# Router-weight transposes, down biases and category bias in the expert stage of a two-layer block, on one core

**Trace summary.** The page is one execution under the profiler, slowest core; times in us unless marked ns, Lnnn a source line. Parts: engine busy times, 40 slices in busy tenths (PEclk is TensorE's granted clock), DMA queues, the critical chain, the costliest instruction groups (busy, mean ns, idle before and its releaser), DMA issues. The chain is left out here.

```text
span 509.2 us, 9865 instructions
## 1 busy us (share of the span) xinstructions
PE 410.1 (81%) x3489; PEld 322.4 (63%) x3489; DVE 380.8 (75%) x709; ACT 234.1 (46%) x421; POOL 174.8 (34%) x149
## 2 busy tenths in 40 slices
PE   2596884999998596008997985999999999999992
PEld 0465673687666342006475774888888978888882
DVE  6958998566465768989337888498778797798775
ACT  2299881632133259854269992342222242242220
POOL 6576774059595100000834663300211212101001
PEclk9998987879898799555999996999999999999997
DMA  8300001100111111200022210000000000000000
GB/s 330 157 1 1 1 3 44 37 0 28 47 42 41 43 46 52 61 22 1 0 58 59 58 37 4 1 3 0 1 1 2 0 2 1 1 22 1 22 22 21
DMA packets 20636, 16.23 MB, mean 32 GB/s; under 512 B 2288, under 2 KB 19056, under 8 KB 20208
## 3 DMA queue, kind: packets, MB, share of 16 engines
q1 hardware_dynamic: 20592, 15.64, 9.4%
HBM read 14.58 MB, written 1.05 MB: 31 GB/s over the span
## 5 line engine op out<-in xcount | busy, mean ns | idle before, releaser
L1513 ACT ACTIVATE arena<-PS,small 128x512 f32<-128x512 f32 x64 | 44.0, 688 | 115.5 <-PE PS L1438 115.5
L1453 PE MATMUL PS<-t_moe,arena 128*128 128x128 f32 x512 | 69.3, 278 | 1.3 <-DVE arena L1621 1.2
L1453 PEld LDWEIGHTS PS<-t_moe,arena 128*128 128x128 f32 x512 | 64.4, 191 | 8.4 <-DVE arena L1621 4.7
L1621 DVE SCALAR_TENSOR_TENSOR arena<-PS,t_moe,arena 128x512 f32<-128x512 f32 x64 | 48.0, 750 | 25.2 <-issue 19.2
L1641 DVE SCALAR_TENSOR_TENSOR arena<-PS,arena 128x128 f32<-128x128 f32 x192 | 53.7, 342 | 3.8 <-PE PS L1453 3.7
L1436 PE MATMUL PS<-mod_high,powers 128*128 128x512 f32 x128 | 55.7, 435 | 0.0
L1438 PE MATMUL PS<-mod_high,powers 128*128 128x512 f32 x128 | 50.4, 394 | 0.0
L1437 PE MATMUL PS<-mod_low,powers 128*128 128x512 f32 x128 | 50.0, 391 | 0.0
L1550 POOL TENSOR_TENSOR arena<-arena 128x512 f32<-128x512 f32 x8 | 8.3, 1042 | 108.4 <-DVE arena L1651 108.4
L436 PE MATMUL PS<-arena 128*128 128x128 f32 x256 | 37.0, 291 | 10.5 <-POOL arena L538 10.5
L436 PEld LDWEIGHTS PS<-arena 128*128 128x128 f32 x256 | 36.0, 206 | 14.4 <-ACT arena L490 8.8
(11 more groups left out here) (296 smaller groups left out, 899.1 us busy)
## 6 DMA issues: line engine op xcount, KB each, us to landing
chosen<-w_subject SPq DMA_DIRECT2D x64, 64.0 KB, 1.8
chosen<-w_category SPq DMA_DIRECT2D x40, 64.0 KB, 1.8
t_moe<-moe_w SPq DMA_DIRECT2D x1, 1625.5 KB, 12.3
spare<-w_category SPq DMA_DIRECT2D x24, 64.0 KB, 1.8
X<-x_fm SPq DMA_DIRECT2D x1, 1024.0 KB, 4.8
chosen<-x_tm SPq DMA_DIRECT2D x1, 1024.0 KB, 7.4
out<-arena SPq DMA_DIRECT2D x4, 256.0 KB, 2.3
t_attn<-attn SPq DMA_DIRECT2D x2, 321.5 KB, 8.2
```

The source lines that it names most:

```text
L1453: ins = pe.matmul(to[:, t * P:(t + 1) * P], HH[u % 3][:, t * P:(t + 1) * P], w, start=k >= 2 or (k == 0 and t == 0), stop=k >= 2, skip_gro ...
L1513: act.activation(SB[u % 3], bank(2 + u % 2), ACT.Silu, bias=gbias[:, k:k + 1]).then_inc(mo["s"], 1)
L1621: dve.scalar_tensor_tensor(HH[u % 3], bank(u % 2), bias, SB[u % 3], ALU.add, ALU.mult).then_inc(mo["hh"], 1)
```

**Starting point.**

- median of 3 runs: 508.82 us (508.31 to 509.75)
- time of the profiled execution: 511.14 us
- span of its profile: 509.2 us
- TensorE busy: 410.1 us (81%)
- TensorE weight loads: 322.4 us (63%)
- VectorE busy: 380.8 us (75%)
- ScalarE busy: 234.1 us (46%)
- GpSimd busy: 174.8 us (34%)
- 360 to 400 us: TensorE, VectorE busy of 40.00 us: 40.00, 31.29 us
- 360 to 480 us: granted TensorE clock: 1.00

**Reference program.**

```python
def _L1_cond2_ref(x, cat_ids, W, b):
    selected_W = W[cat_ids]
    selected_b = b[cat_ids]
    return jnp.einsum('bti,bio->bto', x, selected_W) + selected_b[:, None, :]

def _L1_ffn_ref(x, ...):
    for j in range(C):                                   # C = 2
        gate = (xf @ router_W[j] + router_b[j]) / TEMP
        _, ids = jax.lax.top_k(gate + gate_bias[j], TOPK)
        sel = (ids[:, :, None] == jnp.arange(E)[None, None, :]).any(axis=1)
        weights = jax.nn.softmax(jnp.where(sel, gate, -jnp.inf), axis=-1)
        h = jnp.einsum('nh,ehi->eni', xf, exp_Wup) + exp_bup[:, None, :]
        h = jax.nn.silu(jnp.einsum('eni,eij->enj', h, exp_Wg) + exp_bg[:, None, :]) * h
        eo = jnp.einsum('eni,eih->enh', h, exp_Wdown) + exp_bdown[:, None, :]
        combined = jnp.einsum('ne,enh->nh', weights, eo)
        ...                                              # shared expert: share_out, with share_bdown
        y = xf + combined + share_out
        xf = y * jax.lax.rsqrt(jnp.mean(y * y, axis=-1, keepdims=True) + EPS) * norm_w[j]
```

**Change tried.** Weights for a tile now stand 32 columns apart, so that one transpose takes all four tiles of a chunk (128 columns) at once. The down biases stand four times along the rows, each masked to one tile's columns, so that one product with 512 columns serves the chunk in place of four with 128. This product works on rounded operands in one pass: the weights and the biases are each held as a high and a low part in separate rows. VectorE makes the masked biases once, in the subject stage, and three more small operations for the weights of each router group. In the category stage the bias comes into the tile by a product of the one-hot rows with the bias rows, one for each tile ahead of its four sequence products; the product that made the biases ahead is gone there, and VectorE copies where it added.

```diff
@@ tables of columns, allocation
+         ("rest", 1)]
-       ("bdn", P), ("norm", 2 * P), ...
+       ("bdn", P), ("bias2", P), ("norm", 2 * P), ...
+        def rounded(name, n):
+            at = arena_at[0]
+            region(n)
+            return nc.alloc_sbuf_tensor_at(name, [P, n], f32r, offset=arena_base + 4 * at)[:, :]
+        WW = 32
+        BIAS4, BIAS_HIGH = rounded("bias4", CT), rounded("bias_high", P)
@@ own_pe
-            pe.wait_ge(l_sel, 16)
-            pe.matmul(bank(6)[:, 0:B], bias[IDS, :], HOT[IDS, 0:N:S], start=True, stop=True).then_inc(own["ps"], 1)
+            if i == 0:
+                pe.wait_ge(l_sel, 16)
+                pe.matmul(bank(6)[:, 0:B], bias[IDS, :], HOT[IDS, 0:N:S], start=True, stop=True).then_inc(own["ps"], 1)
...
+                        if i == 1:
+                            pe.matmul(o, HOT[IDS, t * P:(t + 1) * P], bias[IDS, :], start=True, stop=False,
+                                      skip_group_check=True, tile_position=(32, 0))
                         for q in range(4):
                             b = 4 * t + q
                             ins = pe.matmul(o[32 * q:32 * q + 32, :], X[:, b * S:(b + 1) * S], matrix(i, b),
-                                            start=True, stop=True, tile_position=(0, 32 * q))
+                                            start=i == 0, stop=True, tile_position=(0, 32 * q), skip_group_check=i == 1)
@@ down_bias_dve, own_dve
+        def down_bias_dve(dve):
+            dve.wait_ge(l_moe, 16)
+            rest = K["rest"]
+            link(dve.tensor_scalar(BIAS_HIGH, MW["bdn"], -1.0, None, ALU.mult))
+            link(dve.scalar_tensor_tensor(BIAS_HIGH, BIAS_HIGH.bitcast(f32), rest, MW["bdn"], ALU.mult, ALU.add))
+            link(dve.tensor_tensor(BIAS4.rearrange("p (t f) -> p t f", t=TPC), over(BIAS_HIGH.bitcast(f32), 1, TPC),
+                                   over(K["gmask"], 2, P), ALU.mult))
         def own_dve(dve, i):
+            if i == 0:
+                down_bias_dve(dve)
...
-                dve.tensor_tensor(h, p_, over(own_bias[:, c * CB:(c + 1) * CB], 2, S), ALU.add).then_inc(own["h"], 1)
+                if i == 0:
+                    dve.tensor_tensor(h, p_, over(own_bias[:, c * CB:(c + 1) * CB], 2, S), ALU.add).then_inc(own["h"], 1)
+                else:
+                    dve.tensor_copy(chunk(H, c), bank(4 + c)).then_inc(own["h"], 1)
@@ expert stage: memory
-        WX = region(2 * TILES * 8)
+        WX = region(2 * TILES * WW)
+        arena_at[0] = 3 * FT * N
+        WT = [rounded(f"weights_t{i}", P) for i in range(2)]
+        W_HIGH = rounded("weights_high", TILES * E)
@@ beside
-                    for t in range(TPC):
-                        at_t = 8 * (TPC * n + t)
-                        ins = pe.transpose(bank(7)[0:8, t * P:(t + 1) * P], WX[:, at_t:at_t + 8], K["ident"])
-                    ins.then_inc(mo["wT_ps"], 1)
+                    pe.transpose(bank(7)[:, 0:P], WX[:, n * TPC * WW:(n + 1) * TPC * WW], K["ident"]).then_inc(mo["wT_ps"], 1)
                 if k == 7:
                     pe.wait_ge(mo["wT"], n + 1)
-                    rows = 64 if n < CH else 8
-                    wt = chunk(HOT, n % CH)
-                    for t in range(TPC):
-                        ins = pe.matmul(bank(6)[:, t * P:(t + 1) * P], wt[0:rows, t * P:(t + 1) * P],
-                                        MW["bdn"][0:rows, :], start=False, stop=True, skip_group_check=True)
-                    ins.then_inc(mo["acc_ps"], 1)
+                    pe.matmul(bank(6), WT[n % 2], BIAS4, start=False, stop=True, skip_group_check=True)\
+                        .then_inc(mo["acc_ps"], 1)
@@ weights, combine, moe_dve
-                dve.tensor_tensor(w3, ta, over(rsm[:, 0:nt], 2, E), ALU.mult).then_inc(mo["w"], 1)
+                for copy in range(2):
+                    link(dve.tensor_tensor(wx[:, :, 8 * copy:8 * copy + E], ta, over(rsm[:, 0:nt], 2, E), ALU.mult))
+                link(dve.tensor_copy(high, wx[:, :, 0:E]))
+                dve.tensor_tensor(wx[:, :, 16:16 + E], wx[:, :, 0:E], high.bitcast(f32), ALU.subtract).then_inc(mo["w"], 1)
...
-                    at_w = 8 * (TPC * n + t) + e
+                    at_w = WW * (TPC * n + t) + e
...
-                    dve.tensor_copy(chunk(HOT, n % CH)[0:8, :], bank(7)[0:8, :]).then_inc(mo["wT"], 1)
+                    dve.tensor_copy(WT[n % 2], bank(7)[:, 0:P]).then_inc(mo["wT"], 1)
```

More of the change, by code:

```diff
@@ L45 @@
          ("npre", S), ("npost", S), ("ncloze", S),
-         ("empty", 1), ("hmask", HG), ("gmask", G), ("index", 1), ("tri", E * E), ("ones", P), ("magic", 1), ("minus_magic", 1)]
+         ("empty", 1), ("hmask", HG), ("gmask", G), ("index", 1), ("tri", E * E), ("ones", P), ("magic", 1), ("minus_magic", 1),
+         ("rest", 1)]
 COND = [("W1", 32), ("b1", 1), ("vrep", P), ("blend", 2 * TR), ("tau_raws", 1), ("tau_ctx", 1)]
@@ L53 @@
 MOE = [("Wup", E * P), ("Wgt", E * P), ("Wdn", E * P), ("Sup", 2 * P), ("Sgt", P), ("Sdn", P),
-       ("bdn", P), ("norm", 2 * P), ("rW", 2 * E), ("rb", 2 * E), ("gb", 2 * E),
+       ("bdn", P), ("bias2", P), ("norm", 2 * P), ("rW", 2 * E), ("rb", 2 * E), ("gb", 2 * E),
        ("bup", E), ("bgt", E), ("sbup", 2), ("sbgt", 1)]
@@ L110, in program @@
         ARENA = 21504
+        arena_base = -(-nc.sbuf_base // 32) * 32
         arena = sb("arena", ARENA)
@@ L1339, in own_pe @@
                         o = PS[:, 4 * CT + t * P:4 * CT + (t + 1) * P]
-                        if t == 2 * TPC:
-                            pe.wait_ge(own["tok"], own_past[i]["tok"] + 1)
+                        if t == 2 * TPC and i == 0:
+                            pe.wait_ge(own["tok"], 1)
+                        if i == 1:
+                            pe.matmul(o, HOT[IDS, t * P:(t + 1) * P], bias[IDS, :], start=True, stop=False,
+                                      skip_group_check=True, tile_position=(32, 0))
                         for q in range(4):
@@ L1344, in own_pe @@
                             ins = pe.matmul(o[32 * q:32 * q + 32, :], X[:, b * S:(b + 1) * S], matrix(i, b),
-                                            start=True, stop=True, tile_position=(0, 32 * q))
+                                            start=i == 0, stop=True, tile_position=(0, 32 * q), skip_group_check=i == 1)
                         ins.then_inc(own["ps"], 1)
                 if c:
-                    pe.wait_ge(own["tok"], own_past[i]["tok"] + c + 1)
+                    pe.wait_ge(own["tok"], own_past[i]["tok"] + c + (i == 0))
                     for t in range((c - 1) * TPC, c * TPC):
@@ L1353, in own_act @@
         def own_act(act, i):
-            act.wait_ge(own["ps"], own_past[i]["ps"] + 1)
-            act.activation(own_bias, bank(6)[:, 0:B], ACT.Copy).then_inc(own["tok"], 1)
+            if i == 0:
+                act.wait_ge(own["ps"], 1)
+                act.activation(own_bias, bank(6)[:, 0:B], ACT.Copy).then_inc(own["tok"], 1)
             for c in range(CH):
-                act.wait_ge(own["ps"], own_past[i]["ps"] + TPC * (c + 1) + 1)
+                act.wait_ge(own["ps"], own_past[i]["ps"] + TPC * (c + 1) + (i == 0))
                 act.activation(chunk(TOK, c), bank(4 + c), ACT.Copy).then_inc(own["tok"], 1)
@@ L1529, in moe_pool @@
         def moe_pool(pool):
-            pool.wait_ge(own["tok"], CH + 1 + CH + 1)
+            pool.wait_ge(own["tok"], CH + 1 + CH)
             pool.memset(half, -0.5).then_inc(mo["half"], 1)
@@ L1601, in weights @@
                 nt = TPC * len(GROUPS[g])
-                first = 8 * TPC * GROUPS[g][0]
-                w3 = WX[:, first:first + 8 * nt].rearrange("p (t e) -> p t e", t=nt)[:, :, 0:E]
+                first = WW * TPC * GROUPS[g][0]
+                wx = WX[:, first:first + WW * nt].rearrange("p (t x) -> p t x", t=nt)
+                high = W_HIGH[:, 0:nt * E].rearrange("p (t e) -> p t e", t=nt)
                 ta = TA[:, 0:nt * E].rearrange("p (t e) -> p t e", t=nt)
@@ L1810, in _ @@
             attention_pe(pe, 1, lambda e, j: e.wait_ge(own["h"], j // 2 + 1))
-            own_pe(pe, 1, chosen2, MW["bdn"], lambda e, c: e.wait_ge(at["y"], PARTS + 2 * c + 2))
+            own_pe(pe, 1, chosen2, MW["bias2"], lambda e, c: e.wait_ge(at["y"], PARTS + 2 * c + 2))
             moe_pe(pe)
@@ L1877, in constants @@
         "ones": np.ones((P, P)), "magic": np.full((P, 1), MAGIC),
-        "minus_magic": np.full((P, 1), -MAGIC)})
+        "minus_magic": np.full((P, 1), -MAGIC),
+        "rest": (q // 8 == 1)[:, None]})
 def kernel(**inputs):
@@ L1915 @@
     x = a["x"].reshape(N, D)
+    down_bias = np.concatenate([a["L1_ffn_exp_bdown"], twice(a["L1_ffn_share_bdown"].reshape(1, -1))])
     arrays = {
@@ L1935 @@
             "Sup": a["L1_ffn_share_Wup"], "Sgt": a["L1_ffn_share_Wg"], "Sdn": a["L1_ffn_share_Wdown"],
-            "bdn": np.concatenate([a["L1_ffn_exp_bdown"], twice(a["L1_ffn_share_bdown"].reshape(1, -1)),
-                                   below(32 - 8, a["L1_cond2_b"])]),
```

(2 more changed lines are left out.)

**Forecast.** TensorE was taken to set the pace in the expert stage and to work nearly without a break in the category stage. Terms: -10.1 + 3.5 + 0.8 + 0.3 = -5.5 us, so 503.3 us, range 499.0 to 507.2 us.

**Effect.** Slower: a run takes 2.9% more time than it did.

| | before | changed |
|---|---|---|
| median | 510.35 us (10 runs, 507.88 to 514.91) | 525.56 us (10 runs, 523.05 to 528.41) |
| ratio | | 1.0287 (95% interval 1.0243 to 1.033) |
| span of the profiled execution | 509.2 us | 526.0 us |
| first product of the category stage | 319.34 us | 320.83 us |
| first product of the expert stage | 326.04 us | 343.09 us |

Of the 16.8 us between the two spans 15.6 lie in the category stage. The expert stage, where 10 us were to be saved, is 0.3 us shorter. The remaining 1.5 us come up in stages of which the change touches little; over the profiles of this study the category stage began anywhere between 316.10 and 321.00 us, in no order that follows the edits.

The account below looks back on a forecast made before the run.

Parts of the forecast that it names:

- a break of 0.17 us: Expert stage, before 413.15 us: a break between wide products that, if it stays, makes two of them 0.65 us, not 0.46.
- its worst case: Category stage: 0.17 us on both sides of sixteen products, +5.4 us; three router chunks: VectorE gives back 2 us; about 510.7 us.
- the term for the category stage: Category stage: sixteen 32-row products, 3.5 us, less about 0.4 us for the removed product; +3.5 us taken with some breaks.
- the gain in the expert stage: Expert stage: fewer transposes and bias products save TensorE about 1.27 us a chunk, eight times, 10.1 us in all.
- The price of a chunk: Expert stage, each chunk: 0.33 us saved on transposes and 0.84 to 1.03 us on bias products, together about 1.27 us.
- the three new VectorE operations: After each router group: near 0.26 us each, reaching TensorE mainly in the first chunk, +0.8 us.
- preparing the masked biases: Preparation of the block-diagonal biases: mostly hidden behind TensorE's products, +0.3 us.

**Why the prediction was wrong: 503.3 us forecast, 525.56 us measured.**

The main cause of the slowdown is the category stage. The change puts a product of 32 rows and all 128 columns (the category bias) ahead of the four sequence products of each tile, which use all rows and 32 columns each. The stage went from 6.7 to 22.3 us. With this part alone added to the old kernel the time was 528.99 us in one run, and with this part alone taken out of the changed kernel it was 506.29 us, against 525.56 us with everything. The 15.6 us have three parts, told apart by two further kernels:

- **The products themselves, 4.1 us.** With the four bias products of a chunk made one after the other, ahead of its sequence products, the stage took 10.80 us at full clock, 4.1 us above the 6.70 us of the old kernel (two changes of tiling a chunk are left in it). The prediction said +3.5 us: 0.22 us a product, less 0.4 us for a removed product, and about as much again for some breaks. This part was nearly right.
- **Breaks at each change of tiling, 3.6 us.** With the products alternating, but over all 128 rows, the stage took 14.38 us, also at full clock. A tile then takes 0.77 us, as it does with 32 rows before the clock falls; the bare products take 0.22 us (the bias, two passes of 0.11 us) and 0.24 us (the four sequence products in the old kernel). The prediction had seen a break of 0.17 us in the old trace, allowed some 0.4 us for all of them in its sum, and put a further 5.4 us into its worst case. The Trainium skill, "TensorEngine Tiling (Array Packing)", section "Key Properties", states that changing the tiling mode drains TensorE; the trace agrees, with 0.31 us more for a tile than the products account for, at two changes a tile. A wait of the sequence products for the sum that they continue is a second candidate; it can be no more than a small part, as the old kernel has such breaks where no sum is continued: its four transposes between sequence products take 0.58 us (321.65 to 322.23), where four in the expert stage take 0.44 us, 0.14 us more for one change.
- **Half clock, about 7.9 us.** In the changed kernel the granted clock fell from 1.00 to 0.50 some 4 us after the stage began, and the tile went from 0.77 to 1.31 us. The stage took 22.26 us against 14.38 us with the bias products over 128 rows, a difference that is the clock's but for some tenths of a microsecond of smaller breaks. The prediction had no such term: it took the full clock of the old stage for granted. That TensorE works without a break is no guarantee of it: it counted as busy for 5.00 of 5.00 us while it ran at 0.50. The section "HAM oscillation — how this bites in real kernels" of the Trainium skill's "TensorE: Matmul & The Clock Gate" puts the fall of the clock down to gaps in which TensorE idles; here the trace differs, with no gap that the profile counts as idle. The breaks stand inside the time counted as busy, but they alone do not do it: with 128 rows the tile took the same 0.77 us and the clock stayed at 1.00.

So the step that failed is the term for the category stage: +3.5 us said, +15.6 us measured. The direction turned on it.

The second step that failed is the gain in the expert stage, 10.1 us said. The price of a chunk was about right: 1.27 us forecast, and 1.4 us measured where TensorE sets the pace (chunks 1 and 2, 20.36 to 18.96 us); chunks 3 and 5 gave 1.1 us each and the last one 1.8 us. Wrong was to count it eight times. In the chunks where a router group ends (0, 4 and 6) VectorE sets the pace: TensorE's waits for it rose from 1.2 to 6.4 us, and chunk 4 became 0.3 us longer. Chunk 6 became 1.6 us longer, since behind its wait of 1.86 us the granted clock fell to 0.50 for some 3 us; with the category stage put back the clock stayed at 1.00 there and the chunk was 0.3 us longer, like chunk 4. Without the category part the expert stage took 180.7 us in the profile against 183.2 us before; 3.1 us of this lay in two units at half clock, so that by estimate some 5.5 us were gained at equal clock. The prediction had allowed 0.8 us for the three new VectorE operations, mainly in chunk 0, and 2 us in all three chunks only in its worst case. With these operations moved one or three units later, and the category stage as in the old kernel, the long waits fell from 1.9 to 1.2 us, and the time to 503.69 us (ratio to the old kernel 0.9868, interval 0.9818 to 0.9919); that this is close to the 503.3 us forecast is chance, as the category part is not in it. The other half of the added wait stayed, some 0.7 us a group in chunks 4 and 6. It fits that TensorE arrives earlier at a VectorE that is not faster: the first unit of chunk 4 takes 2.83 us where it took 3.64 us. No run tests this alone.

Two smaller terms: preparing the masked biases was said to cost 0.3 us, and the stage that it shares was no longer by the timeline (the subject stage to the second attention shifts by the same 1.5 us at both ends). And chunk 0 began with three units largely at half clock in the profiled execution, 13.6 us where they took 9.5 us. That is no part of the 15.6 us. Its first 1.9 us are still the low clock of the category stage, which rose again at about 344.9 us; the cause of the second fall, from about 348.5 to 355.3 us, stays open. Such a fall showed also in the profile with the category stage put back, right behind a stage at full clock, in that with the category part alone, and shorter in that with the bias products over 128 rows; not in those of the old kernel, of the grouped bias products and of the moved router operations. In all of them the 32 narrow router products (six columns each) run just ahead of these units.

What is not settled: why it takes both alternation and 32 rows to lose the clock. The run with 128 rows also drops the row tiling, so the number of active rows and the kind of tile were changed together.

**What to carry to other kernels.**

A product that is cheap by its columns is not cheap between products of another tiling: count two breaks for each, read from the trace at an existing change of tiling, and group products of one tiling. (The grouped order timed here loses part of the bias, so it would need another way to open the sums.) When a change fills a stage with products that use a part of the array, give the half clock a place among the rivals with its own price (here about 7.9 of 15.6 us), even where the profile will show TensorE busy throughout. And a saving on the bounding engine counts only in the stretches where the next engine has room: look at the chunks in which that engine has the most to do, not at the mean one.

**What the runs showed of the hardware that was not expected.**

- TensorE can be busy without a gap in the profile and still fall to half clock: 0.50 from 326 us to the end of the stage at 343 us with 32-row products alternating with column-tiled ones; 1.00 in the same stage with the same count of products over 128 rows, and 1.00 with the 32-row products grouped.
- A wait of TensorE for another engine can cost more than its length. Over four kernels with the new router operations in place (the changed one, and those with the category stage put back, with the bias products grouped and with the bias products over 128 rows) TensorE waited 1.86 to 1.89 us for VectorE in each of chunks 4 and 6. Behind four of these eight waits the granted clock fell to 0.50, and in the changed kernel chunk 6 took 1.3 us more by it than with the category stage put back (23.04 against 21.70 us).
- A VectorE operation on 48 elements took three times as long beside a GpSimd operation as one on 96 elements without: in the old kernel 0.80 us (the router weights of chunk 4; the lines below, VectorE and then GpSimd), against 0.26 us for the same line in chunk 0. In the changed kernel the pair of them took 1.05 us at 435.46 us while GpSimd was at work on 512 elements from 435.15 to 436.19 us. The Trainium skill, "SBUF — State Buffer", section "SBUF: two separate sides", states that VectorE and GpSimd share a pair of ports that one of them holds for a whole instruction; the times agree with that.

```profile
417.84 0.80 DVE L1610 TENSOR_TENSOR arena<-arena 128x48 f32<-128x48 f32 x1
```

```profile
417.53 1.04 POOL L1550 TENSOR_TENSOR arena<-arena 128x512 f32<-128x512 f32 x1 [9.32 <-DVE arena L1651]
```
